# Block-diagonal solves, an inverse's first level on VectorE, and new instruction orders in a gated delta-rule layer

### What does this kernel compute?

```python
x = L0_attn_hidden_states                                  # 4 x 256 x 256
h = _layernorm(x) * (1 + ca) + sa                          # ca, sa, ... from silu(c) @ wmod
# attention, 16 heads of 128:
q, k, v = _short_conv(h @ Wq, conv_q), _short_conv(h @ Wk, conv_k), _short_conv(h @ Wv, conv_v)
q, k = _l2norm(q) * SCALE, _l2norm(k)
g_eff = -exp(A_log) * softplus(h @ Wf1 @ Wf2 + dt_bias)     # one per 16 channels
beta = sigmoid(h @ Wb)
def step(S, inp):                                          # 256 steps
    S = S * exp(gt)[..., None]
    delta = bt[..., None] * (vt - einsum('bhk,bhkv->bhv', kt, S))
    S = S + kt[..., None] * delta[:, :, None, :]
    return S, einsum('bhk,bhkv->bhv', qt, S)
y = o * silu(h @ Wg + bg)
attn = (y * rsqrt(mean(y * y) + EPS) * norm_w) @ Wo
x = x + ga * attn
x = x + gb * ffn(_layernorm(x) * (1 + cb) + sb)            # 32 experts, top 8, and a shared one
```

### What was edited?

The solves' inverse `XC` and the short explains' `A6` become 128x128 block-diagonal matrices, so that `solve` and the explains 0 and 2 are one 128-row matmul each; ScalarE first copies the whole solution of slots 0 and 2 to `ds`, which the explain reads, and then puts the rows into `dl`. The first level of the inverse, `mult_1(b, 0)` on TensorE, becomes two multiplications and a transposition on VectorE. The scaled keys of level 0 are made for odd tokens alone, and the product takes the plain keys. The three steps of each convolution are called apart, and the order of each engine's list in the loop is new.

```diff
-            A6 = hb("A6", [P, BU, 64])
+            A6 = hb("A6", [P, BU, P])
-            XC = hb("XC", [P, NU, 64])
-            M0, M1 = hb("M0", [P, NU, 32]), hb("M1", [P, NU, 32])
+            XC = hb("XC", [P, NU, P])
+            M0, M1 = hb("M0", [P, 3, NU, 32]), hb("M1", [P, NU, 32])
-            dl = hb("dl", [P, NU, P])
+            dl, ds = hb("dl", [P, NU, P]), hb("ds", [P, P])
...
+                    def solved(c, k):
+                        act.wait_ge(s_solve, nth(s_solve, c, k + 1))
+                        act.copy(ds[:, :], bC[:, 0:P]).then_inc(s_ds, 1)
...
                     def rows(c, k):
-                        act.wait_ge(s_solve, nth(s_solve, c, k + 1))
+                        if k % 2:
+                            act.wait_ge(s_solve, nth(s_solve, c, k + 1))
+                            of = bC[:, 0:P]
+                        else:
+                            act.wait_ge(s_ds, nth(s_ds, c, k // 2 + 1))
+                            of = ds
                         for p in range(2):
-                            last = act.copy(dl[lane(p), 2 * (k // 2) + (p ^ k % 2), :], bC[lane(p), 0:P])
+                            last = act.copy(dl[lane(p), 2 * (k // 2) + (p ^ k % 2), :], of[lane(p), :])
...
-                        act.copy(A6[:, :, :], px64[:, :, 0, :])
                         for b_ in range(BU):
+                            act.copy(A6[lane(b_), :, lane(1 - b_)], px64[lane(b_), :, 0, :])
...
-                        dve.tensor_tensor(KQ[:, lv, 0, :], dec[:, lv, :], K[:, :], ALU.mult).then_inc(s_scaled, 1)
+                        to, of, f = (later(t, 1) if lv == 0 else t for t in (KQ[:, lv, 0, :], K[:, :], dec[:, lv, :]))
+                        dve.tensor_tensor(to, f, of, ALU.mult).then_inc(s_scaled, 1)
...
-                    def first_step(b):
-                        dve.wait_ge(s_m1, nth(s_m1, b, 1))
-                        dve.tensor_tensor(M0[:, :, :], bM1[:, 0:NU * 32].rearrange("p (n j) -> p n j", n=NU),
-                                          bc(cc, P, 32), ALU.mult).then_inc(s_x0, 1)
+                    def first_step(b, k):
+                        if k == 0:
+                            dve.wait_ge(s_ev, nth(s_ev, b, 2))
+                        else:
+                            dve.wait_ge(s_x0, nth(s_x0, b, k))
+                        if k == 1:
+                            dve.transpose(M0[:, 1].rearrange("p n j -> p (n j)"), M0[:, 0].rearrange("p n j -> p (n j)"))\
+                               .then_inc(s_x0, 1)
+                        else:
+                            of = (A[:, 0, :, :], None, M0[:, 1])[k]
+                            dve.tensor_tensor(M0[:, k], of, bc(cc, P, 32), ALU.mult).then_inc(s_x0, 1)
...
                     def solve(c, k):
-                        passed()
-                        for p in range(2):
-                            r = lane(p)
-                            last = pe.matmul(bC[r, 0:P], XC[r, k, :], R[r, k, :], start=True, stop=True)
+                        last = pe.matmul(bC[:, 0:P], XC[:, k, :], R[:, k, :], start=True, stop=True)
...
                     def explain(c, k):
-                        pe.wait_ge(s_dl, nth(s_dl, c, k + 1))
+                        if k == 1:
+                            pe.wait_ge(s_dl, nth(s_dl, c, 2))
+                        else:
+                            pe.wait_ge(s_ds, nth(s_ds, c, k // 2 + 1))
...
-                                last = pe.matmul(bC[lane(1 - b_), P:2 * P], A6[lane(b_), blk, :],
-                                                 dl[lane(b_), 2 * blk + b_, :], start=True, stop=True)
+                        else:
+                            last = pe.matmul(bC[:, P:2 * P], A6[:, k // 2, :], ds[:, :], start=True, stop=True)
...
                     def body(c, b, a, n):
                         if b:
                             products(b, 1)
-                            mult_1(b, 0)
                         if c:
                             explain(c, 0)
                             project_g(c)
+                        if b:
+                            mult_1(b, 1)
+                        if c:
                             solve(c, 1)
                         if b:
-                            mult_1(b, 1)
                             products(b, 2)
+                            mult_2(b, 1)
                             products(b, 3)
...
```

More of the change, by code:

```diff
@@ L244, in build @@
             s_l5, s_l6, s_l7 = hsem("s_l5", 1), hsem("s_l6", 1), hsem("s_l7", 1)
+            s_ds = hsem("s_ds", 2)
             s_wide, s_sqz, s_won, s_R = hsem("s_wide", 1), hsem("s_sqz", 1), hsem("s_won", 1), hsem("s_R", 1)
@@ L248, in build @@
             s_ev, s_sse, s_c, s_X, s_XT = hsem("s_ev", 6, SHARED), hsem("s_sse", 1), hsem("s_c", 3), hsem("s_X", 6, SHARED), hsem("s_XT", 5, SHARED)
[L249 removed]
+            s_x0, s_take, s_z, s_qn = hsem("s_x0", 3), hsem("s_take", 3, SHARED), hsem("s_z", 1), hsem("s_qn", 2)
             s_fr, s_ms = hsem("s_fr", 1), primed(hsem("s_ms", 2))
@@ L421, in body @@
                     def body(c, b, a, n, late=False):
-                        if b:
-                            load_cg(b)
                         if a:
+                            load_cv(a)
                             load_cq(a)
+                            load_decay(a, 6)
                         if n:
+                            load_wv(n)
                             load_ck(n)
@@ L430, in body @@
                         if a:
-                            load_decay(a, 4)
+                            load_decay(a, 1)
+                            load_decay(a, 5)
+                        if n:
+                            load_wq(n)
+                        if b:
+                            load_wg(b)
+                        if a:
+                            load_decay(a, 2)
+                        if n:
+                            load_decay(n, 0)
+                        if a:
                             load_decay(a, 3)
                         if b:
-                            load_wg(b)
-                        if n:
-                            load_wq(n)
+                            load_wo(b)
+                            load_cg(b)
                         if a:
[L438 to L448, removed]
+                            load_decay(a, 4)
                             load_decay(a, 7)
-                            load_decay(a, 5)
                         if late:
@@ L482, in _ @@
                     pool.tensor_tensor(rstd[:, :], veps[:, :], halfs[:, 0, :], ALU.pow).then_inc(s_rstd, 1)
-                    for t in (A, Aq, AqT, XC):
+                    for t in (A, Aq, AqT, XC, A6):
                         last = pool.memset(t, 0.0)
@@ L529, in body @@
                             scale(b, 7)
-                            query_norm(b)
-                        if c:
-                            out_norm(c)
+                            key_norm(b)
                         if a:
@@ L535, in body @@
                             scale(a, 1)
+                        if c:
+                            out_norm(c)
+                        if b:
+                            query_norm(b)
                     pipeline(pool, first, body, UNITS - 2)
@@ L585, in silu_k @@
                             act.wait_ge(s_scaled, nth(s_scaled, a, 8, 1))
-                            act.wait_ge(s_diag, nth(s_diag, a, 1, 1))
+                            act.wait_ge(s_prod, nth(s_prod, a, 1, 1))
                         act.activation(K[:, :], Kr[:, :], ACT.Silu).then_inc(s_K, 1)
@@ L630, in half_step @@
                     def half_step(b, lv):
-                        act.wait_ge(s_m1, nth(s_m1, b, lv + 1))
+                        act.wait_ge(s_m1, nth(s_m1, b, lv))
                         act.copy(M1[:, :, :], pm).then_inc(s_M, step_of(s_M, lv))
@@ L663, in half_step_5 @@
                     def half_step_5(b):
-                        act.wait_ge(s_m1, nth(s_m1, b, 6))
+                        act.wait_ge(s_m1, nth(s_m1, b, 5))
                         for p0 in (32, 96):
@@ L676, in inverse @@
                             r = slice(32 * q, 32 * q + 32)
-                            c0 = 32 * (q % 2)
-                            last = act.copy(XC[r, :, c0:c0 + 32], XT[r, :, :])
+                            last = act.copy(XC[r, :, r], XT[r, :, :])
                         last.then_inc(s_inv, 1)
@@ L685, in inverse_5 @@
                             r = slice(p0, p0 + 32)
-                            last = act.mul(XC[r, :, 32:64], bM2[r, 0:NU * 32].rearrange("p (n j) -> p n j", n=NU), -1.0)
+                            last = act.mul(XC[r, :, p0 + 32:p0 + 64], bM2[r, 0:NU * 32].rearrange("p (n j) -> p n j", n=NU), -1.0)
                         last.then_inc(s_inv5, 1)
@@ L732, in body @@
                         if c:
+                            solved(c, 0)
                             rows(c, 0)
@@ L735, in body @@
                             tap_k(a)
```

(140 more changed lines are left out.)

19 lines of the change are left out of this document (4 added, 15 removed).

### Where does the old version spend its time?

One profiled execution on the slowest core, in us unless ns is written; L12 is line 12 of the kernel. 1 busy time (PEld: TensorE's weight loads), 2 busy tenths in 40 slices (PEclk: granted clock), 3 DMA queues, 4 the chain that ended last, 5 costly groups with the idle time before them and its releaser, 6 DMA issues. The chain is left out here.

```text
span 1077.9 us, 58183 instructions
## 1 busy us (share of the span) xinstructions
PE 979.4 (91%) x23240; PEld 609.4 (57%) x23240; DVE 839.3 (78%) x2127; ACT 588.6 (55%) x1826; POOL 306.3 (28%) x368
## 2 busy tenths in 40 slices
PE   6436999999999999999999999999999974999997
PEld 5213556666666666666656666666666643544446
DVE  4786877888888888888888888888888845577772
ACT  1124366776666667666666666676677640433330
POOL 2022233343433333334434333333343411000000
PEclk9857799999999999999999999999999995999999
DMA  4044333334333344333333333333333320055551
GB/s 135 11 136 124 128 107 113 115 106 115 119 108 103 105 114 120 118 117 111 104 116 120 105 103 107 120 117 112 121 108 117 102 64 20 20 193 187 193 171 40
DMA packets 98067, 119.76 MB, mean 111 GB/s; under 512 B 26448, under 2 KB 58576, under 8 KB 98032
## 3 DMA queue, kind: packets, MB, share of 16 engines
q1 hardware_dynamic: 98032, 119.26, 36.1%
HBM read 113.85 MB, written 5.37 MB: 111 GB/s over the span
## 5 line engine op out<-in xcount | busy, mean ns | idle before, releaser
L1149 PE MATMUL pX<-hT,wh 128*128 (+1 forms) x512 | 263.6, 639 | 18.0 <-DVE Kr L873 15.8
L495 POOL TENSOR_TENSOR KQ<-dec,Q 128x256 f32<-128x256 f32 x256 | 203.4, 820 | 147.1 <-ACT Q L594 67.7
L921 DVE TENSOR_TENSOR KQ<-dec,K 128x512 f32<-128x512 f32 x256 | 184.6, 731 | 29.1 <-DMA dec<-decay_dram 29.1
L1149 PEld LDWEIGHTS pX<-hT,wh 128*128 128x128 f32 x512 | 89.6, 195 | 94.2 <-issue 90.2
L625 ACT COPY dl<-pM 64x128 f32<-64x128 f32 x256 | 65.9, 257 | 100.5 <-PE pM L1315 96.8
L633 ACT COPY M<-pM 128x128 f32<-128x128 f32 x128 | 34.0, 265 | 130.8 <-PE pM L1276 129.3
L515 POOL TENSOR_TENSOR rms<-ms,halfs 128x4 f32<-128x4 f32 x32 | 32.2, 1006 | 225.8 <-DVE ms L990 225.8
L1276 PE MATMUL pM<-X,A 32*32 32x32 f32 x5120 | 73.6, 194 | 14.3 <-DVE Aq L934 11.6
L1276 PEld LDWEIGHTS pM<-X,A 32*32 32x32 f32 x5120 | 56.2, 107 | 51.4 <-issue 45.8
L873 DVE SCALAR_TENSOR_TENSOR Kr<-pX,cw,Kr 128x510 f32<-128x510 f32 (+2 forms) x96 | 71.4, 743 | 10.3 <-ACT Kr L570 5.7
L1241 PEld LDWEIGHTS pW<-KQ 128*32 128x32 f32 x5120 | 55.4, 112 | 40.6 <-issue 36.2
(11 more groups left out here) (212 smaller groups left out, 1872.6 us busy)
## 6 DMA issues: line engine op xcount, KB each, us to landing
dec<-decay_dram SPq DMA_DIRECT2D x256, 256.0 KB
wh<-Wh_dram SPq DMA_DIRECT2D x128, 128.0 KB, 4.5
cwb<-route_dram SPq DMA_DIRECT2D x32, 512.0 KB, 3.8
wo<-Wo_dram SPq DMA_DIRECT2D x32, 128.0 KB, 5.4
w<-w_dram SPq DMA_DIRECT2D x64, 64.0 KB, 1.9
decay_dram<-lev SPq DMA_DIRECT2D x8, 256.0 KB, 4.6
decay_dram<-lev SPq DMA_DIRECT2D x1, 2048.0 KB, 9.0
lev<-wmod_dram SPq DMA_DIRECT2D x1, 1536.0 KB, 6.4
```

The costliest lines, as they stand in the source:

```text
L495: pool.tensor_tensor(later(KQ[:, lv, 1, :], s), later(dec[:, lv, :], s), later(Q[:, :], s), ALU.mult).then_inc(s_qscaled, 1)
L921: dve.tensor_tensor(KQ[:, lv, 0, :], dec[:, lv, :], K[:, :], ALU.mult).then_inc(s_scaled, 1)
L1149: last = pe.matmul(ps, wh[:, w, c, :], columns_of(u, c), start=c == 0, stop=c == DC - 1)
```

### How fast was the old version?

| | |
|---|---|
| time, median of 3 | 1090.4 us (1086.98 to 1092.9) |
| the profiled execution's own time, its span | 1079.78 us, 1077.9 us |
| TensorE matmul (PE) busy | 979.4 us, 91% |
| TensorE weight load (PEld) busy | 609.4 us, 57% |
| VectorE (DVE) busy | 839.3 us, 78% |
| ScalarE (ACT) busy | 588.6 us, 55% |
| GpSimd (POOL) busy | 306.3 us, 28% |
| DMA | 119.76 MB, mean 111 GB/s |
| mean granted TensorE clock | 0.956 |

### What was expected?

TensorE was taken to bound the head loop: 0.38 + 0.5 + half of the 0.4 us wait, about 1.1 us a unit, 34 us over 31 units, cut to 25 us by VectorE and decay waits, giving 1065 us, 1040 to 1090.

### What happened to the run time?

New time over old: 0.960, so faster.

The kernel after takes 1045.99 us (median of 4, 1044.88 to 1051.44) against 1091.65 us before (median of 4, 1086.98 to 1092.98): a ratio of 0.960, 95% interval 0.955 to 0.964. The profiled executions differ by 34.2 us (1079.78 and 1045.53 us). The other 11 us of the timed difference are not in the traces: the profiled execution of before is shorter than all four timed ones, and in other comparisons its median was 1083.4, 1090.7 and 1089.8 us.

The account below looks back on a forecast made before the run.

Parts of the forecast that it names:

- TensorE sets the pace.: In the loop over the 32 head units TensorE is the limit, at 24.6 us a unit.
- The room that the forecast gave VectorE: VectorE waits 21 us in 400 for TensorE at one line; at 23.5 us a unit most is gone.
- The first product leaves TensorE, 0.38 us.: The inverse's first product leaves TensorE, saving 0.38 us from its start to the start of the next phase.
- Solves and explains, 0.5 us a unit by guess.: Four solves and two explains as single 128-row matmuls save 0.08 us each, about 0.5 us a unit.
- Half of TensorE's 0.4 us wait for `Aq`.: Half of TensorE's 0.4 us a unit wait at the inverse's first product goes; it may reappear at the second.
- a quarter to a third of the gain lost to VectorE and decay waits.: VectorE's added passes and decay waits take back a quarter to a third of the gain; 25 us come off.
- the forecast's own sum: Savings on TensorE of about 1.1 us a unit over 31 units, 34 us, before losses to VectorE and decay waits.
- The other side, +0.4 us a unit to 1103 us.: New orders put VectorE's chain or decay loads ahead of TensorE; units wait 1.5 us more, about 1103 us; slower 0.12.

### Why was the forecast right in direction and too small?

The forecast was 1065 us, in a range of 1040 to 1090; measured were 1045.99 us. Faster was right; the gain was larger than the 25 us expected: 45.7 us by the timed medians, 34.2 us between the two profiled executions.

**Main cause of the measured 4.0%.** TensorE's stream, its time in a unit without its waits, became 0.8 us shorter (24.2 to 23.4 us), and the new orders freed VectorE of a wait for a decay load that would have eaten most of that. With both code changes in the old orders the kernel ran at 0.987 of the time before (0.983 to 0.991), and with the new orders at 0.960. In the old orders a unit hardly changed in the trace, 24.50 us after 24.65, although TensorE's stream was shorter: VectorE stood waiting for the level-1 decay, 1.2 us a unit, and TensorE then waited for VectorE. Moving only the level-1 scaling behind the third convolution on VectorE, as the new order has it, brought the unit to 23.79 us and the ratio to 0.968. What lies between 0.968 and 0.960 is the rest of the new orders and the halved level-0 scaling, which were not told apart; of the 0.32 us a unit between them, 0.18 us is TensorE's idle time (0.28 to 0.10 us).

**"TensorE sets the pace."** Only half the truth. TensorE was busy 392.6 us of 400 before, which reads like a sole limit, but with its new passes and its wait for the load VectorE needed about 24.5 us a unit in the old orders. The room that the forecast gave VectorE, 19.8 us of 400 in which it waited for TensorE at the growth of the inverse, shrank to 5.0 us there. The tightness could be read before: VectorE's groups showed 14.3 us of decay waits in 400. That TensorE's wait for `Aq`, a masked product that VectorE copies, was their far end fits this, but no run shows it.

**The first product leaves TensorE, 0.38 us.** Right: with the inverse's first product put back on TensorE in the new kernel, undisturbed units take 23.77 in place of 23.38 us.

**Solves and explains, 0.5 us a unit by guess.** The forecast took 0.08 us off each of four solves and two short explains. It was about right in size, wrong in place. With each of the six put back as a pair of 64-row matmuls in the new kernel, undisturbed units take 0.44 us more. By phases, the four solves and two explains themselves gained only 0.06 us together (a solve takes 0.42 us where a phase of 128x32 tiles follows, 0.32 us where one of 128x128 tiles does, 0.37 us before). The rest is in the phases behind them: three projections of 1.81 in place of 1.92 us, a transposition of 0.53 in place of 0.59 us. The forecast took the tile-shape change as a cost to subtract from each new matmul; its removal behind them is most of the gain, and it comes only where an order puts phases of 128x128 tiles side by side.

**Half of TensorE's 0.4 us wait for `Aq`.** Too little: it went altogether; that line of matmuls waited 6.1 us in 400 before and 0.5 us after.

**The step that failed: "a quarter to a third of the gain lost to VectorE and decay waits."** The forecast took these waits off its sum; the new orders remove them. VectorE's decay wait fell from 14.3 to 1.1 us in 400, TensorE's idle time from 0.46 to 0.10 us a unit, although VectorE does two more passes. Without that discount the forecast's own sum was 34 us, and the profiled executions differ by 34.2 us. That the two agree so closely is in part luck: the stream gave 0.83 us a unit where the forecast counted 0.88, the waits 0.35 us where it counted 0.2, and the timed difference is larger than both. The discount would have been too small in the old orders, where most of the gain was lost. A new order of all lists was taken as a risk to the gain, when the profile named a wait that an order can remove.

**The other side, +0.4 us a unit to 1103 us.** The forecast feared that the new orders would make each unit wait 1.5 us more. It did not come, but waits of that kind were near: the new load list under the old engine orders takes 1264.81 us, and one load moved ahead in the old list 1130.51 us.

Open stays why the timed difference, 45.7 us, is 11 us larger than that of the profiled executions. Units of the old-order kernels vary from one to the next (24.0 to 25.4 us before, nearly all at 23.4 us after), so their executions may vary more; this was not shown.

### What carries over to other kernels?

When the busiest engine is shortened, first look for the engine that stands close behind it, and for its waits on loads: if its loop is as long, most of the gain stays away until that wait is gone. Here one operation moved to where its data has landed gave 1.9% of the time, and the two code changes had given 1.3% without it. Judge a change of matmul shape by its neighbours: here a 128x128 matmul on 128 columns took 0.42 us between phases of smaller tiles and 0.22 us among phases of its own tile shape. In a queue with fixed order, try moving the consumer before moving the load: here a load asked for earlier made another one late.

### What did the hardware show beside this?

A matmul of 128x128 on 128 columns costs about as much as two of 64x64 on the diagonal, 0.32 to 0.42 us against 0.37 us, though half of its products are with zeros.

When the loads were out of step, TensorE stood idle 3.6 us in the unit shown, and later in it its granted clock fell to the lower level. Busy time by stretch of the run with the new load list under the old engine orders (columns as above; the granted clock is the third number from the end):

```profile
509.60:513.10 3.50, 0.00 (x0) 0.00 (x0) 0.94 (x3) 0.00 (x0) 0.00 (x0) 1.00 0.52 154
517.65:521.36 3.71, 3.71 (x11) 1.17 (x4) 2.54 (x10) 1.51 (x6) 1.69 (x2) 0.50 0.58 162
522.08:523.90 1.82, 1.82 (x6) 0.58 (x4) 1.75 (x7) 0.58 (x2) 0.72 (x1) 1.00 0.55 178
```

And its projections there:

```profile
517.65 3.78 PE L1169 MATMUL pX<-hT,wh 128*128 x4
...
522.08 1.88 PE L1169 MATMUL pX<-hT,wh 128*128 x4
```

At 0.50, which is 1.2 GHz, the projection took 3.78 us, and 1.88 us at 1.00, which is 2.4 GHz. The engine had stood idle before the clock fell, and was busy without a break in the stretch before it rose. The Trainium skill, page TensorE: Matmul & The Clock Gate, What's actually happening, calls the throttled state the default that activity releases; these rows agree. So a wait of TensorE costs more than its length once the clock follows it: from 300 to 700 us the mean granted clock of that run was 0.88, against 1.00 before and after, and part of its 16% is projections at half speed.
